# A different order of work in the sort stage of a two-layer decoder kernel

## The chip, the cores and the metric

The kernel runs on one core of a Trainium2 chip. The metric is device microseconds of one execution, and lower is better. The engines are named as in the profile: PE is TensorE (matrix products and transposes), PEld its weight loads, DVE is VectorE, ACT is ScalarE, POOL is GpSimd, and SP is the engine that starts most of the transfers.

## What is computed

8192 tokens of 128 values go through two decoder layers. Each layer is a cross attention and a feed-forward block with experts, all added to a residual. Cut to what matters here:

```python
x = x + _L0_xattn_ref(_layernorm(x), ctx_1024, ...)
x = x + _L0_ffn_ref(_layernorm(x), ...)      # 15 experts, top 3, and a shared expert
x = x + _L1_xattn_ref(_layernorm(x), ctx_1024, ...)
x = x + _L1_ffn_ref(_layernorm(x), ...)      # 16 experts, top 2, and a shared expert

def _L0_ffn_ref(x, gate_w, fc1_w, ...):
    scores = jax.nn.softmax(xt @ gate_w.T, axis=-1)
    topk_w, topk_idx = jax.lax.top_k(scores, 3)
    topk_w = topk_w / (jnp.sum(topk_w, axis=-1, keepdims=True) + 1e-20)
    ...

def _L1_xattn_ref(h, enc, wq, bq, wk, bk, wv, bv, wo, bo):
    k = jnp.einsum('bke,hed->bhkd', enc, wk) + bk[None, :, None, :]
    v = jnp.einsum('bke,hed->bhkd', enc, wv) + bv[None, :, None, :]
    ...
```

## The kernel before

The kernel runs through stages: attention of layer 0, the **sort stage**, the expert pages, attention of layer 1, and the last feed-forward. The change is in the sort stage alone, `expert_sort` with its helper `second_keys`.

The sort stage goes over the tokens in 16 groups of 512 (FG = 16, each with FT = 4 tiles of 128 tokens). One pass g of its loop does three kinds of work side by side:

- **The shared expert of group g**: gate and up products (L1862, L1867), Gelu on ACT (L1940), the product on DVE (`multiply`, L2081), down (L1874), a copy (L1950), four transposes back (`back_y`, L1882) and the residual (`add_residual`, L2088). SP then stores the result (`store`, L1792).
- **The router of group g+1, and the layer norm of group g+2**. SP loads the tokens of group h (`load`, L1788) into a ring of three buffers. DVE takes the statistics (`statistics`, L1992 to L1999), POOL raises the variance to the power -0.5 (`scales`, L2144), and DVE normalises (L2008). PE transposes (L1834) and multiplies with the router's weights (`logits`, L1843). DVE finds the scores (L2018, L2022), the top three (`route_top`) and the marks (`route_marks`, last L2051). PE ranks the marks (`rank`, L1852, L1854). DVE turns the ranks into row numbers (`place_rows`, L2062 to L2074). POOL scatters the rows with 12 indirect transfers per group (L2160).
- **Keys and values of layer 1 for two context chunks**, `now` = 2g and 2g+1. A chunk of 256 context rows c is loaded by SP (L1648), transposed by PE (`turn`, L1663), copied by ACT (L1697), and multiplied to values (`values`, L1671), which DVE places (`place`, L1728) and SP stores (L1651). It is also projected to keys (`project`, L1677), split in a high part (ACT, `high`, L1702) and a low part (DVE, `low`, L1715), spread by PE in two halves (`stack0`, `stack1`, both L1687), staged by ACT (L1710) and stored by SP (L1655). `was` is 2g-1, the chunk that a pass leaves half done for the next one.

Every engine runs its instructions in the order in which the program writes them, so a waiting instruction holds all behind it. That order is written out by hand in the `for g in range(FG)` loops. On PE, `stack0` of `was` stands ahead of the second up product. On SP, the load of tokens for group g+3 waits for the residual of pass g, since it overwrites that buffer, and stands behind the stores of keys and values that are ahead of it in the list. `stage0` of a chunk overwrites the buffer from which the keys of the chunk before are stored, and waits until that store has landed. `turn` of a chunk waits until the values of the chunk before are placed.

Of the kernel before, what the change touches and what calls it, by code (L numbers as in the profile page):

```python
# [26 lines left out]
AG = TILES // AT  # L27
FT = 4
FN = FT * P
FG = TILES // FT  # L30
# [1704 lines left out]
def expert_sort(nc, ctx, held, mem, dram, x_dram, out_dram, x_stored, keys, keys_done):  # L1735

    def sem(name):
        return ctx.enter_context(nc.semaphore("s_" + name))
# [12 lines left out]
    place, pos_ready = sem("place"), sem("pos_ready")  # L1751
# [30 lines left out]
    def sync(sp, at=None):  # L1782
        def load(h):
            if h >= RING:
                sp.wait_ge(added, h - RING + 1)
            for s, v in x_stored(h):
                sp.wait_ge(s, v)
            sp.dma_start(x[:, h % RING], xg[:, h, :, :]).then_inc(x_loaded[h % RING], 16)  # L1788

        def store(g):  # L1790
            sp.wait_ge(added, g + 1)
            sp.dma_start(og[:, g, :, :], xnew[:, g % 2]).then_inc(stored[g % 2], 16)  # L1792

        if at is not None:
            if at == AG - 4:
                sp.dma_start(gateT[:], dram["gateT0"]).then_inc(tables, 16)
                sp.dma_start(wsh[:].rearrange("p b i f -> p (b i f)"), dram["wsh"]).then_inc(tables, 16)
                sp.dma_start(bsh[:], dram["bsh"]).then_inc(tables, 16)
                sp.dma_start(mem.base[:, 0, :], dram["base"]).then_inc(tables, 16)
                sp.dma_start(mem.stage[:, 0:P], dram["tri"]).then_inc(tables, 16)  # L1800
                for h in range(RING):
                    load(h)
            if at == AG:
                keys["sync"](sp, "weights", 0)
                for c in range(2):
                    keys["sync"](sp, "load", c)
            if at == AG - 2:
                sp.wait_ge(values_set, 6)
                for e in range(ne):
                    sp.dma_start(dram["sorted"][e * REGION:e * REGION + FN, :].rearrange("(p t) d -> p (t d)", t=FT),  # L1810
                                 mem.parts[:].rearrange("p u t k d -> p (u t k d)")[:, 0:FN]).then_inc(padded, 16)
            return
        for g in range(FG):
            if g:
                keys["sync"](sp, "store_values", 2 * g - 1)
            keys["sync"](sp, "load", 2 * g + 2)
            if g:
                keys["sync"](sp, "store_keys", 2 * g - 1)
            keys["sync"](sp, "store_values", 2 * g)
            keys["sync"](sp, "load", 2 * g + 3)  # L1820
            keys["sync"](sp, "store_keys", 2 * g)
            store(g)
            if g + RING < FG:
                load(g + RING)
        keys["sync"](sp, "store_values", AG - 1)
        keys["sync"](sp, "store_keys", AG - 1)

    def tensor(pe, at=None):
        def transpose_x(h):
            pe.wait_ge(xn_ready, h + 1)  # L1830
            if h:
                pe.wait_ge(xT_ready, h)
            for t in range(FT):
                last = nc.tensor.transpose(xt_ps[:, t * P:(t + 1) * P], xn[:, h % RING, t, :], mem.ident[:])  # L1834
            last.then_inc(xT_done, 1)

        def logits(h):
            pe.wait_ge(xT_ready, h + 1)
            if h:
                pe.wait_ge(route, ROUTE * (h - 1) + 2)  # L1840
                pe.wait_ge(place, PLACE * (h - 1) + 1)
            for t in range(FT):
                last = nc.tensor.matmul(logit_ps[:, t * 32:t * 32 + nlog], xT[h % 2][:, t * P:(t + 1) * P],  # L1843
                                        gateT[:, 0:nlog], start=True, stop=True)
            last.then_inc(logits_done, 1)

        def rank(h):
            pe.wait_ge(marks_ready, h + 1)
            if h:
                pe.wait_ge(place, PLACE * (h - 1) + 1)  # L1850
            flat = marks[:].rearrange("p t e -> p (t e)")
            nc.tensor.matmul(rank_ps[:, :], tri[:], flat, start=True, stop=False)  # L1852
            for n in range(1, FT + 1):
                last = nc.tensor.matmul(rank_ps[:, n * NE:], ones[:], flat[:, 0:(FT + 1 - n) * NE],  # L1854
                                        start=False, stop=n == FT)
            last.then_inc(ranks_done, 1)

        def gate(g, b):
            pe.wait_ge(xT_ready, g + 1)
            if g or b:  # L1860
                pe.wait_ge(act_done, 2 * g + b)
            nc.tensor.matmul(gate_ps, wsh[:, b, 0, :], xT[g % 2][:], start=True, stop=True).then_inc(gate_done, 1)  # L1862

        def up(g, b):
            if g or b:
                pe.wait_ge(hidden, 2 * g + b)
            nc.tensor.matmul(up_ps, wsh[:, b, 1, :], xT[g % 2][:], start=True, stop=True).then_inc(up_done, 1)  # L1867

        def down(g):
            if g:  # L1870
                pe.wait_ge(yT_ready, g)
            for b in range(2):
                pe.wait_ge(hidden, 2 * g + b + 1)
                last = nc.tensor.matmul(y0[:, :], wsh[:, b, 2, :], hid[:, b], start=b == 0, stop=b == 1)  # L1874
            last.then_inc(down_done, 1)

        def back_y(g):
            pe.wait_ge(yT_ready, g + 1)
            if g:
                pe.wait_ge(added, g)  # L1880
            for t in range(FT):
                last = nc.tensor.transpose(tail[:, t * P:(t + 1) * P], yT[:, t * P:(t + 1) * P], mem.ident[:])  # L1882
            last.then_inc(y_back, 1)

        if at is not None:
            if at == AG:
                transpose_x(0)
            return
        pe.wait_ge(tables, 16 * 5)
        pe.wait_ge(tri_ready, 1)  # L1890
        pe.wait_ge(values_set, 6)
        logits(0)
        for g in range(FG):
            more = g + 1 < FG
            if g == 0:
                rank(0)
            now, was = 2 * g, 2 * g - 1
            if more:
                transpose_x(g + 1)
            gate(g, 0)  # L1900
            if g:
                keys["tensor"](pe, "values", was)
                keys["tensor"](pe, "project", was)
            up(g, 0)
            gate(g, 1)
            keys["tensor"](pe, "turn", now)
            if g:
                keys["tensor"](pe, "stack0", was)
            up(g, 1)
            if more:  # L1910
                logits(g + 1)
            keys["tensor"](pe, "values", now)
            if g:
                keys["tensor"](pe, "stack1", was)
            down(g)
            keys["tensor"](pe, "project", now)
            if more:
                rank(g + 1)
            keys["tensor"](pe, "turn", now + 1)
            keys["tensor"](pe, "stack0", now)  # L1920
            back_y(g)
            keys["tensor"](pe, "stack1", now)
        keys["tensor"](pe, "values", AG - 1)
        keys["tensor"](pe, "project", AG - 1)
        keys["tensor"](pe, "stack0", AG - 1)
        keys["tensor"](pe, "stack1", AG - 1)
# [58 lines left out]
    def vector(dve, at=None):  # L1985
# [129 lines left out]
        for g in range(FG):  # L2115
            more = g + 1 < FG
            now, was = 2 * g, 2 * g - 1
            if g:
                keys["vector"](dve, "place", was)
            multiply(g, 0)  # L2120
            if g:
                keys["vector"](dve, "low", was)
            if g + 2 < FG:
                statistics(g + 2)
            multiply(g, 1)
            if more:
                route_scores(g + 1)
            keys["vector"](dve, "place", now)
            if more:
                route_top(g + 1)  # L2130
                route_marks(g + 1)
            if g + 2 < FG:
                normalise(g + 2)
            if more:
                place_rows(g + 1)
            keys["vector"](dve, "low", now)
            add_residual(g)
        keys["vector"](dve, "place", AG - 1)
        keys["vector"](dve, "low", AG - 1)

    def gpsimd(pool, at=None):
# [10 lines left out]
        for g in range(FG):  # L2152
            pool.wait_ge(pos_ready, g + 1)
            pool.wait_ge(xn_ready, g + 1)
            for t in range(FT):
                if t == 1 and g + 2 < FG:
                    scales(g + 2)
                for k in range(KTOP):
                    col = t * KTOP + k
# [479 lines left out]
```

## Time and profile before

| | us |
|---|---|
| median of three executions | 1801.21 (1799.66 to 1803.11) |
| the profiled execution | 1806.66 |
| its span | 1805.0 |
| sort stage in it, first scatter to last keys store | about 395 to 702 |

The span runs from the first to the last instruction of the core. Over the whole span PE is busy 88%, DVE 71%, ACT 59% and POOL 52%. Those are means over five stages with different limits, so the sort stage has to be read by itself. In it a pass of the loop takes between 18 and 20 us.

### The profile page before, as it was taken

What the parts mean: (1) busy time and instruction counts of PE and PEld (TensorE: products, weight loads), DVE (VectorE), ACT (ScalarE), POOL (GpSimd) and SP (SyncE); (2) the same over time, 40 slices, a digit from 0 to 9 for tenths busy, and PEclk for the clock granted to TensorE, in tenths of its full rate; (3) what the DMA queues carried; (4) which work ended last, traced back from release to release, by engine and by line L of the source; (5) the groups of instructions that cost most, each with busy time, mean ns of one, the idle gap of its engine ahead of it and who ended that gap; (6) DMA issues with size and microseconds to landing.
All of it is one profiled execution on the core that took longest, in us unless ns stands there. A gap on an engine that the chain in (4) does not pass through costs nothing. (4 is left out here: it accounts for less than half of the span.)

```text
span 1805.0 us, 42898 instructions
## 1 busy us (share of the span) xinstructions
PE 1584.3 (88%) x13077; PEld 1229.1 (68%) x13077; DVE 1282.4 (71%) x3581; ACT 1059.8 (59%) x1937; POOL 944.5 (52%) x1075
## 2 busy tenths in 40 slices
PE   7999999977877875999972888888879999999998
PEld 6888888855545553555532777777757777777776
DVE  3999999975665662555433888888767778786875
ACT  3777777744544542555532777677655666656564
POOL 4444444436666673333327777777135656555554
PEclk9999999998888886999985999999989999999999
DMA  2433344445555654667762666676620101010100
GB/s 79 101 94 93 93 103 101 117 151 181 200 191 174 207 195 169 198 208 212 209 176 67 180 190 198 183 199 188 175 68 19 28 26 35 17 35 17 35 12 24
DMA packets 187059, 223.31 MB, mean 124 GB/s; under 512 B 22432, under 2 KB 138784, under 8 KB 186816
## 3 DMA queue, kind: packets, MB, share of 16 engines
q1 hardware_dynamic: 170688, 184.39, 34.0%
q0 software_dynamic: 16256, 37.51, 7.8%
q8 instruction: 56, 0.92, 0.2%
q14 instruction: 59, 0.48, 0.1%
HBM read 117.75 MB, written 87.29 MB: 114 GB/s over the span
## 5 line engine op out<-in xcount | busy, mean ns | idle before, releaser
L1597 POOL TENSOR_TENSOR ff_hl<-probs,ff_hh 128x512 fp32r<-128x512 f32 x128 | 166.5, 1301 | 198.3 <-ACT ff_hh L1301 198.3
L926 POOL DMA_INDIRECT parts<-paged,slot_now x192 | 186.0, 969 | 74.8 <-issue 53.3
L2160 POOL DMA_INDIRECT sorted<-s_xn,s_posu x192 | 185.2, 965 | 64.5 <-issue 56.8
L623 ACT ACTIVATE probs<-probs 128x1024 f32<-128x1024 f32 x128 | 137.3, 1073 | 107.0 <-DVE probs L784 99.8
L463 PE MATMUL bank<-qk,wd 128*128 128x256 f32 x768 | 144.0, 311 | 40.8 <-DVE qk L746 30.4
L489 PE MATMUL bank<-kst,qst 128*128 128x256 f32 x1024 | 164.5, 304 | 8.4 <-DVE probs L784 5.1
L1295 ACT ACTIVATE probs<-bank 128x512 f32<-128x512 f32 x176 | 105.1, 597 | 89.9 <-PE bank L1167 86.2
L489 PEld LDWEIGHTS bank<-kst,qst 128*128 128x128 f32 x1024 | 140.2, 194 | 17.6 <-issue 10.0
L463 PEld LDWEIGHTS bank<-qk,wd 128*128 128x128 f32 x768 | 106.3, 195 | 63.8 <-issue 37.5
L502 PE MATMUL bank<-ident,probs 128*128 128x128 f32 x1024 | 137.0, 277 | 13.2 <-ACT probs L623 12.1
L630 ACT COPY probsT<-bank 128x512 f32<-128x512 f32 x256 | 138.6, 598 | 10.1 <-PE bank L502 5.5
L894 POOL TENSOR_TENSOR probs<-probs,rowmax 128x512 f32<-128x512 f32 x64 | 69.6, 1088 | 119.2 <-DVE rowmax L776 119.2
L502 PEld LDWEIGHTS bank<-ident,probs 128*128 128x128 f32 x1024 | 114.8, 142 | 22.9 <-issue 13.8
L2421 POOL DMA_DIRECT2D p_w<-in_wpage x62 | 35.9, 579 | 155.5 <-issue 155.5
L2348 DVE COPY p_y<-bank 128x512 f32<-128x512 f32 x62 | 42.9, 692 | 101.4 <-PE bank L2279 91.2
L1301 ACT CAST ff_hh<-probs 128x512 fp32r<-128x512 f32 x128 | 79.1, 618 | 60.7 <-DVE probs L1502 34.3
L2319 ACT ACTIVATE probsT<-bank,p_w 128x512 f32<-128x512 f32 x62 | 42.6, 687 | 98.1 <-PE bank L2271 98.1
L1687 PE MATMUL bank<-qk,wd 128*128 128x256 f32 x256 | 61.2, 376 | 42.2 <-DVE qk L1715 39.6
L1495 DVE TENSOR_TENSOR probsT<-bank,probs 128x512 f32<-128x512 f32 x88 | 60.4, 687 | 52.4 <-PE bank L1167 23.2
L518 PE MATMUL bank<-probsT,vst 128*32 128x64 f32 x4096 | 88.9, 224 | 5.9 <-ACT probsT L630 3.7
L1495 DVE TENSOR_TENSOR xcT<-bank,probs 128x512 f32<-128x512 f32 x88 | 60.5, 687 | 46.7 <-PE bank L1167 28.0
L668 ACT CAST qst<-bank 128x256 fp32r<-128x256 f32 x256 | 83.4, 387 | 7.6 <-PE bank L463 7.6
(277 smaller groups left out, 4473.6 us busy)
## 6 DMA issues: line engine op xcount, KB each, us to landing
kst<-kstage SPq DMA_DIRECT2D x128, 128.0 KB
vals<-vst SPq DMA_DIRECT2D x32, 512.0 KB, 3.8
keys<-kstage SPq DMA_DIRECT2D x32, 512.0 KB
kst<-keys SPq DMA_DIRECT2D x128, 128.0 KB
vst<-vals SPq DMA_DIRECT2D x32, 512.0 KB
p_x<-sorted SPq DMA_DIRECT2D x62, 256.0 KB, 2.7
paged<-p_y SPq DMA_DIRECT2D x62, 256.0 KB, 3.6
p_w<-in_wpage POOLq DMA_DIRECT2D x62, 194.0 KB, 3.6
```

Of the source, the lines that this page charges most:

```text
L463: last = nc.tensor.matmul(out, mem.stack[:, i, part, 2 * (n % 2) + jj, :], mem.qk[:, part, i * AN:(i + 1) * AN], start=(part == 0), stop=( ...
L489: last = nc.tensor.matmul(scores[:, j * 256:(j + 1) * 256], mem.qst[:, g.u, j * AT + t, b, :], mem.kst[:, g.u, :, j, t * P + b * S:t * P + ...
L502: last = nc.tensor.transpose(pT_ps[:, hp * P:(hp + 1) * P], mem.probs[:, t, hp * P:(hp + 1) * P], mem.ident[:])
L518: last = nc.tensor.matmul(o_ps[32 * (hp % 4):32 * (hp % 4) + 32, col + b * S:col + (b + 1) * S], mem.vst[:, g.u, (2 * t + b) * HP + hp, :] ...
L623: nc.scalar.activation(mem.probs[:, t, :], mem.probs[:, t, :], ACT.Exp).then_inc(exp_done, 1)
L630: nc.scalar.copy(mem.probsT[:, half, :], pT_ps[:, half * 512:(half + 1) * 512]).then_inc(pT_ready, 1)
L668: last = nc.scalar.copy(mem.qst[:, h.u, 2 * AT * n:2 * AT * (n + 1), b, b * S:(b + 1) * S], src[:, :, b, :])
L926: nc.gpsimd.indirect_dma_start(out=mem.parts[:, h.u, t, k, :], out_offset=None, in_=dram["paged"], in_offset=bass.IndirectOffsetOnAxis(ap= ...
L1295: nc.scalar.activation(activated[:, n], gate_ps[n], act_fn).then_inc(act_done, 1)
L1495: nc.vector.tensor_tensor(product[n], up_ps[n], activated[:, n], ALU.mult)\
L1597: nc.gpsimd.tensor_tensor(hl[b % LAG], hid[:, n], hh[b % LAG].bitcast(F32), ALU.subtract).then_inc(h_lo, 1)
L2160: nc.gpsimd.indirect_dma_start(out=dram["sorted"], in_=xn[:, g % RING, t, :], in_offset=None, out_offset=bass.IndirectOffsetOnAxis(ap=posu ...
```

## The change

In the sort stage, four of the hand-written orders are changed. No instruction is added or taken out.

- PE: `turn` and `stack0` go in front of `rank`; `values` of the second chunk goes behind `rank`, in the same pass. Before, it ran in the next pass behind the first gate product.
- DVE: `low` of the first chunk goes from behind `place_rows` to in front of `normalise`. `statistics` goes in front of `low` of `was`. `place` of the second chunk goes from the head of the next pass to the end of this one.
- SP: `store` and `load` of tokens go in front of the keys store of this pass, and the values store of the second chunk goes from the head of the next pass to behind that load.
- POOL: the power is issued behind six of the twelve scatters, where it was behind three.

```diff
         for g in range(FG):
-            if g:
-                keys["sync"](sp, "store_values", 2 * g - 1)
             keys["sync"](sp, "load", 2 * g + 2)
             if g:
                 keys["sync"](sp, "store_keys", 2 * g - 1)
             keys["sync"](sp, "store_values", 2 * g)
             keys["sync"](sp, "load", 2 * g + 3)
-            keys["sync"](sp, "store_keys", 2 * g)
             store(g)
             if g + RING < FG:
                 load(g + RING)
-        keys["sync"](sp, "store_values", AG - 1)
+            keys["sync"](sp, "store_values", 2 * g + 1)
+            keys["sync"](sp, "store_keys", 2 * g)
         keys["sync"](sp, "store_keys", AG - 1)
...
             if g:
-                keys["tensor"](pe, "values", was)
                 keys["tensor"](pe, "project", was)
             up(g, 0)
...
             keys["tensor"](pe, "project", now)
+            keys["tensor"](pe, "turn", now + 1)
+            keys["tensor"](pe, "stack0", now)
             if more:
                 rank(g + 1)
-            keys["tensor"](pe, "turn", now + 1)
-            keys["tensor"](pe, "stack0", now)
+            keys["tensor"](pe, "values", now + 1)
             back_y(g)
             keys["tensor"](pe, "stack1", now)
-        keys["tensor"](pe, "values", AG - 1)
...
-            if g:
-                keys["vector"](dve, "place", was)
             multiply(g, 0)
+            if g + 2 < FG:
+                statistics(g + 2)
             if g:
                 keys["vector"](dve, "low", was)
-            if g + 2 < FG:
-                statistics(g + 2)
             multiply(g, 1)
...
                 route_marks(g + 1)
+            keys["vector"](dve, "low", now)
             if g + 2 < FG:
                 normalise(g + 2)
             if more:
                 place_rows(g + 1)
-            keys["vector"](dve, "low", now)
             add_residual(g)
-        keys["vector"](dve, "place", AG - 1)
+            keys["vector"](dve, "place", now + 1)
         keys["vector"](dve, "low", AG - 1)
...
             for t in range(FT):
-                if t == 1 and g + 2 < FG:
+                if t == 2 and g + 2 < FG:
                     scales(g + 2)
```

## Rows read from the trace of the kernel before

**Rows 1.** The page's first line.
```profile
span 1805.0 us, 42898 instructions
```
**Rows 2.** Waits by line, 434 to 662 us; total, times, longest, in us.
```profile
DVE s_st L1992 <- DMA s_x<-x: 12.5, 11, 2.0
```
**Rows 3.** Timeline, SP, 400 to 700 us; start, duration, engine, line; L1788 loads tokens.
```profile
412.97 0.96 SPq L1788 DMA_DIRECT2D s_x<-x  x1
...
546.95 0.33 SPq L1655 DMA_DIRECT2D keys<-kstage  x1
547.33 0.43 SPq L1792 DMA_DIRECT2D x<-s_xnew  x1
547.87 0.87 SPq L1788 DMA_DIRECT2D s_x<-x  x1
...
644.34 0.80 SPq L1788 DMA_DIRECT2D s_x<-x  x1
...
688.00 0.33 SPq L1655 DMA_DIRECT2D keys<-kstage  x1
```
**Rows 4.** Timeline, DVE, one pass of the loop; idle time ahead in brackets.
```profile
539.61 0.23 DVE L2051 TENSOR_TENSOR s_marks<-s_pair,s_onehot 128x64 fp32r<-128x64 f32 x1
540.07 1.15 DVE L2008 TENSOR_SCALAR s_xn<-s_x,s_mv,s_rstd 128x128 f32<-128x128 f32 x4
541.25 0.22 DVE L2062 TENSOR_TENSOR s_ranks<-bank,base 128x64 f32<-128x64 f32 x1
...
542.59 0.48 DVE L1715 SCALAR_TENSOR_TENSOR qk<-bank,bqk,qk 128x256 fp32r<-128x256 f32 x1
545.29 0.69 DVE L2088 TENSOR_TENSOR s_xnew<-bank,s_x 128x512 f32<-128x512 f32 x1 [2.23 <-PE bank L1882]
...
553.13 0.87 DVE L1992 BATCH_NORM_STATS2 s_st<-s_x 128x6 f32<-128x128 f32 x4 [1.64 <-DMA s_x<-x]
...
554.56 0.75 DVE L2081 SCALAR_TENSOR_TENSOR probs<-bank,s_bsh,probs 128x512 f32<-128x512 f32 x1
...
555.61 0.85 DVE L1728 TENSOR_TENSOR vst<-bank,bv 64x256 f32<-64x256 f32 x2
...
559.26 0.23 DVE L2051 TENSOR_TENSOR s_marks<-s_pair,s_onehot 128x64 fp32r<-128x64 f32 x1
```
**Rows 5.** Timeline, PE, the same pass.
```profile
540.02 0.59 PE L1854 MATMUL bank<-s_marks,s_ones 128*128 128x64 f32 x4
...
543.21 1.19 PE L1687 MATMUL bank<-qk,wd 128*128 128x256 f32 x4 [2.14 <-DVE qk L1715]
...
551.64 0.71 PE L1687 MATMUL bank<-qk,wd 128*128 128x256 f32 x4 [0.25 <-DVE qk L1715]
552.19 1.02 PE L1867 MATMUL bank<-xcT,s_wsh 128*128 128x512 f32 x2
...
553.93 0.69 PE L1671 MATMUL bank<-wv,oT 128*64 128x64 f32 x16
```
**Rows 6.** Transfers by line, whole execution; count, KB each, median us from issue to landing.
```profile
s_x<-x SPq DMA_DIRECT2D x16, 256.0 KB, 4.9
...
ff_x<-x SPq DMA_DIRECT2D x16, 256.0 KB, 3.1
```
**Rows 7.** Timeline, ACT: a table load in this pass, and the stage's end.
```profile
547.80 1.28 ACT L1940 ACT_TABLE_LOAD   x1
...
693.27 0.58 ACT L1710 CAST kstage<-bank 128x512 fp32r<-128x512 f32 x1 [2.86 <-DMA keys<-kstage]
```
**Rows 8.** Timeline, POOL, the same pass.
```profile
550.26 0.96 POOL L2160 DMA_INDIRECT sorted<-s_xn,s_posu  x1 [0.30 <-issue]
554.71 1.04 POOL L2144 TENSOR_TENSOR s_rstd<-s_veps,minus_half 128x4 f32<-128x4 f32 x1 [3.49 <-DVE s_veps L1999]
```
**Rows 9.** Busy time by stretch; the figure behind POOL's is PE's granted clock.
```profile
537.50:540.50 3.00, 0.73 (x7) 0.61 (x6) 2.82 (x21) 0.63 (x2) 2.25 (x3) 1.00 0.96 376
540.50:547.50 7.00, 4.86 (x21) 4.06 (x21) 3.12 (x12) 1.85 (x4) 5.41 (x6) 0.51 0.27 84
```

## The prediction

> **What bounds the kernel now.** I first took the page's span, 1805.0 us [rows 1], and then left the page, because the change is in one stage whose limit a mean over five stages hides. The table of waits for the middle of the sort stage comes next. It names a transfer among the causes: DVE's statistics wait for the load of tokens 11 times, 12.5 us in all, though no engine there is full [rows 2]. The timelines of one pass then close the circle. Its zero is the end of the marks, 539.61 + 0.23 = 539.84, and times in passes below are counted from there:
>
> - `add_residual` runs from 5.45 to 6.14 [rows 4]. SP then issues the keys store at 7.11, the token store at 7.49 and the load at 8.03 [rows 3].
> - The load lands at 13.29, 5.26 us after its issue, and DVE has idled 1.64 us for it. Statistics, then the second `multiply` at 14.72, `place` at 15.77, and the next marks end at 559.49, which is 19.65 [rows 4].
>
> So the loop is a ring: residual, store, load, landing, statistics, second `multiply`, scores, marks, and then ranks, `low`, `stack0`, `back_y` and the residual again. The first and the last load of tokens, 412.97 and 644.34, lie 12 passes apart [rows 3]: 19.28 us a pass.
>
> PE's clock matters beside it. PE has two gaps near the marks, the second of 2.14 us [rows 5]. It was busy 0.73 of 3.0 us, then its granted clock fell from 1.00 (2.4 GHz) to 0.51 (near 1.2 GHz) for 7 us [rows 9]. In that stretch a `stack0` takes 1.19 us against 0.71 later in the pass [rows 5].
>
> **The first half of the new pass: marks to load.** `low` takes the place of `normalise`, at 540.07, which is 0.23; it takes 0.48 [rows 4] and ends at 0.71. `stack0` follows 0.14 later, as 543.21 follows 542.59 + 0.48 [rows 4, 5], so at 0.85 instead of 3.37. At full clock the instruction behind it starts 0.55 later (551.64 to 552.19) [rows 5]: `rank` at 1.40. It takes 0.72 (0.05 after the marks to 540.02 + 0.59, [rows 5]), so the ranks are there at 2.12; `normalise` (1.15, [rows 4]) is over by 1.9 and hides behind that. `place_rows` starts at 2.16 and frees DVE 1.34 later (541.25 to 542.59, [rows 4]), at 3.50. Meanwhile PE does `values` (0.62 up to the next instruction; a whole one takes 0.69, [rows 5]) and `back_y`. Together they end before 3.5 at full clock, or near 3.7 at half, since `back_y` needed 0.9 between 543.21 + 1.19 and 545.29 there [rows 4, 5]. The residual runs from 3.54 to 4.23, 1.9 us sooner.
>
> `place` of the second chunk comes next on DVE (0.85, [rows 4]) and ends at 5.1. The first `multiply` isn't ready then: PE must still do `stack1`, the transposes and a gate product, ACT a copy, a table load of 1.28 [rows 7] and the Gelu. I put the end of that `multiply` at 7.6, so `place` costs nothing in its new slot. If the cover were gone it would cost 0.85.
>
> On SP nothing is left between the residual and the store. The store goes at 4.26 and the load 0.54 later (547.33 to 547.87, [rows 3]), at 4.80 instead of 8.03. Of these 3.2 us, 1.9 are the earlier residual and 1.3 the keys store and its wait. The values store and the keys store move behind the load. Their data was ready, and what waits for them, the placing two chunks on and the next staging, comes over 6 us later.
>
> **When it lands is not in this trace**, as each such load had 512 KB of keys just in front. Bounds from rows: 3.1 us for a lone load of 256 KB in the last stage [rows 6], and 5.26 as in this pass [rows 3, 4]. I take 3.9: it still has the 256 KB token store in front and the median of 4.9 [rows 6] loses the keys, about 1 us at the rate of 376 GB/s that the core reached [rows 9] (512 KB need 1.4). Landing at 8.70, range 7.9 to 10.1.
>
> The Trainium skill (DMA: Bandwidth & Descriptors, section Anatomy of one DMA) puts a transfer at 2.0 us plus bytes over 436 GB/s, fitted for GpSimd's path. That is an estimate of 2.6 us for this load, 3.2 with the store in front; with it the landing would come at 8.0 and a pass would be 0.7 shorter than below. The row of 4.9 speaks against taking it whole.
>
> **The second half: landing to marks.** Statistics take 1.43 up to the next instruction (553.13 to 554.56, [rows 4]): 10.13. `low` of `was` now stands here, until 10.61. On PE `stack0` of `was` waits for it, and behind that in the queue the second up product, the logits, and `values` of the first chunk. PE idles from its `turn`, about 8.9, to 10.75: a new gap of 1.9 us. Then `stack0`, the up product 0.55 later at 11.30, ending 1.02 on at 12.32 [rows 5]; the second `multiply` at 12.36 instead of 14.72. `values` of the first chunk lies 1.74 behind the up product (552.19 to 553.93) and takes 0.69 [rows 5]: 13.73. DVE's scores end before that. `place` starts at 13.76, and the marks end 3.88 later as before (555.61 to 559.49, [rows 4]): **17.6 us a pass at full clock**, against 19.65 in this pass.
>
> **Half clock.** The gap before `stack0` of `now` shrinks to about 1.5 us, and `turn` now fills part of it, so the two gaps that came together before are now half a pass apart. But the new gap of 1.9 comes with another small one in front. If the clock falls there, `stack0` costs 0.43 more, the up product its own 0.85 again, and `values` up to 0.4: 1.2 where part of them is hit, 1.7 where all are. No row shows a gap pattern like this one. I take the fall in every other pass: +0.6, **18.2 us a pass**; bounds 0 and 1.7.
>
> **GpSimd.** Twelve scatters at 1.26 (0.96 and 0.30) and the power with 0.2 around it make 16.4 us [rows 8], below 17.6, so POOL does not become the bound. It idles 3.49 before the power now, waiting for statistics [rows 8]. Behind six scatters it asks for them near 11.3, when they are done (10.13), and delivers near 12.5, while `normalise` comes at 18.3. Behind three it would have idled 2.6 instead, inside POOL's reserve. Worth nothing either way; if the pass fell to 16.4 it would be worth those 2.6.
>
> **The sum.** 13 passes wait for a load (groups 3 to 15 are loaded): 13 x (19.3 - 18.2) = 14.3. Pass 14 has no load and goes from `multiply` straight on: about 2.0. The end of the stage keeps its own chain, in which ACT waits for keys to land, 688.00 to 693.27, 5.27 us [rows 3, 7], but starts from a residual 1.9 sooner; `values` out of its way gives 0.3. Together 18.5 us. The stages behind start that much sooner and are otherwise unchanged. The profiled execution ran 1806.66 for a span of 1805.0, 5.4 above the median; I take the gain as it is from the median: 1801.2 - 18.5 = 1782.7, **1783 us**.
>
> **The rivals.**
> - *Full clock throughout.* For it: the two gaps stand apart. 13 x 1.7 + 4.2 = 26.3: 1775 us.
> - *The load lands no faster.* The engines' transfers may be shared by what is queued behind just as by what was in front, and the values store is now issued only 0.9 us after it, against 1.9 in this pass. Landing at 9.9 adds 1.2: passes of 18.8 to 19.4, gain 4 to 11: about 1794 us.
> - *The keys ring.* Staging of `now` waits for the keys of `was` to land. These are stored near 15.1 and land 5.27 later, at 20.3; staging wants them at 17.6 + 1.6 = 19.2. The 1.1 us are hidden, since `stack1` behind it isn't due before 20.7. If that store took over 6.5 us, the excess would be added to every pass; at 7.3 the pass would be 18.8 or more: about 1793, and with half clock no change.
> - *Slower: a late load now holds PE.* Before, `stack0` of `was` and the second up product didn't wait for the load, only DVE's statistics did. Now they do. With a landing 5.3 after issue (10.1) and the clock at half behind it in every pass, the pass is 17.6 + 1.4 + 1.7 = 20.7: 13 x 1.4 lost, 4.2 won, about +14: 1815 us. It decides where landing and clock together add over 2.0 us to the 17.6. For it: gaps of 1.5 and 1.9 us where the clock already falls in the traced pass. Against it: both ends must meet.
>
> The Trainium skill (TensorE: Matmul & The Clock Gate, section HAM oscillation) warns that a loop whose matrix work waits for a transfer in each pass can lose its full clock in each pass. That is the slower rival's rule; the rows show one fall in the traced pass as the kernel is.
>
> **How the numbers follow.** Forecast 0.42, full clock 0.20, load no faster 0.18, keys ring 0.06, slower 0.10, and 0.04 that another unmoved step sets the pass and nothing changes. About 0.2% (3.6 us) is what a measurement can tell from no change. The load and keys cases give part of their chance to "same". Faster 0.80, same 0.09, slower 0.11. The range takes in full clock with a landing a little sooner, and the slow side of the unshifted load: 1771 to 1800.
>
> **What would show it.** The residual 1.9 us sooner after the marks, the load issued about 0.6 after it, and landing 3.9 later, show the first half. DVE's wait for the load should stand near 1 us, PE's wait for `low` of `was` near 1.9 instead of 0.25, and the wait of POOL for statistics should be gone. The second `multiply` should stand near 12.4 after the marks and passes near 18.2. Wrong would be: a landing of 5 us, half clock behind `stack0` of `was` in most passes, or ACT waiting for keys so long that `stack1` is late.

## The result and the profile after

| | before | after |
|---|---|---|
| median, 8 executions each | 1801.41 us (1799.66 to 1804.92) | 1786.09 us (1780.69 to 1794.42) |
| span of the profiled execution | 1805.0 us | 1779.0 us |

The ratio is 0.992, with a 95% interval of 0.9904 to 0.9936: faster by 15.3 us at the median. The profiled execution is the fastest of its eight (1780.69 us, against 1786.09 at the median), so its trace shows more gain than the median has. The executions now spread over 14 us, where those of before spread over 5.

The first line of the page after:

```profile
span 1779.0 us, 42898 instructions
```

The waits in the middle of the sort stage answer to [rows 2]; total, times, longest. First four more of the kernel before, 434 to 662 us:

```profile
DVE vst L1728 <- PE bank L1671: 34.4, 13, 3.7
PE bank L1687 <- DVE qk L1715: 30.4, 24, 2.3
DVE s_xnew L2088 <- PE bank L1882: 26.4, 12, 2.2
...
DVE probs L2081 <- PE bank L1867: 7.8, 13, 0.6
```

Then the kernel after, 434 to 645 us (lines behind the edits have moved up by two to five):

```profile
DVE probs L2078 <- PE bank L1865: 48.6, 22, 3.6
...
PE bank L1687 <- DVE qk L1715: 37.2, 23, 2.1
...
POOL sorted L2155 <- DVE s_posu L2071: 24.7, 11, 3.9
...
ACT kstage L1710 <- DMA keys<-kstage: 8.5, 4, 2.2
...
DVE s_st L1989 <- DMA s_x<-x: 2.9, 5, 0.7
...
POOL s_rstd L2139 <- DVE s_veps L1996: 0.4, 1, 0.4
```

DVE's wait for the load fell from 12.5 us to 2.9. Its waits of 34.4 us for the values product and 26.4 for the transposes ahead of the residual are no longer among the long ones. What grew is DVE's wait for the up products of PE (L1865), from 7.8 to 48.6 us, and PE's wait for `low` (L1715), from 30.4 to 37.2. GpSimd no longer waits for the statistics but for the row numbers.

SP after: the first and the last load of tokens, and between them the store and load of one pass, then values and keys. They answer to [rows 3].

```profile
408.74 0.44 SPq L1788 DMA_DIRECT2D s_x<-x  x1
...
426.00 0.45 SPq L1788 DMA_DIRECT2D s_x<-x  x1
...
534.66 0.38 SPq L1792 DMA_DIRECT2D x<-s_xnew  x1
535.15 0.44 SPq L1788 DMA_DIRECT2D s_x<-x  x1
535.63 0.54 SPq L1651 DMA_DIRECT2D vals<-vst  x1
536.22 0.45 SPq L1655 DMA_DIRECT2D keys<-kstage  x1
...
624.46 0.44 SPq L1788 DMA_DIRECT2D s_x<-x  x1
```

From 408.74 to 624.46 are 12 passes of 17.98 us, against 19.28 before [rows 3].

DVE after, in the pass from 421.30 us. It is the only one of the 12 that follows no fall of the clock closely and holds none, and the shortest. It answers to [rows 4].

```profile
421.07 0.23 DVE L2048 TENSOR_TENSOR s_marks<-s_pair,s_onehot 128x64 fp32r<-128x64 f32 x1
421.62 0.48 DVE L1715 SCALAR_TENSOR_TENSOR qk<-bank,bqk,qk 128x256 fp32r<-128x256 f32 x1
424.80 0.68 DVE L2085 TENSOR_TENSOR s_xnew<-bank,s_x 128x512 f32<-128x512 f32 x1
...
429.26 0.87 DVE L1989 BATCH_NORM_STATS2 s_st<-s_x 128x6 f32<-128x128 f32 x4 [0.22 <-DMA s_x<-x]
430.66 0.47 DVE L1715 SCALAR_TENSOR_TENSOR qk<-bank,bqk,qk 128x256 fp32r<-128x256 f32 x1
432.89 0.75 DVE L2078 SCALAR_TENSOR_TENSOR probs<-bank,s_bsh,probs 128x512 f32<-128x512 f32 x1 [1.75 <-PE bank L1865]
434.31 0.86 DVE L1728 TENSOR_TENSOR vst<-bank,bv 64x256 f32<-64x256 f32 x2
437.89 0.22 DVE L2048 TENSOR_TENSOR s_marks<-s_pair,s_onehot 128x64 fp32r<-128x64 f32 x1
```

With the end of the marks (421.30) as zero: residual 3.50, load issued 4.70, landed by 7.96, second `multiply` 11.59, `place` 13.01, next marks 16.81. And this is what PE does where a fall of the clock hits the pass, after:

```profile
518.79 0.38 PE L1663 MATMUL bank<-ident,ctx 128*128 128x128 f32 x2
521.10 0.71 PE L1687 MATMUL bank<-qk,wd 128*128 128x256 f32 x4 [1.92 <-DVE qk L1715]
...
526.70 2.95 PE L1872 MATMUL bank<-probs,s_wsh 128*128 128x512 f32 x4
```
```profile
521.50:528.50 7.00, 7.00 (x36) 5.02 (x35) 3.75 (x22) 2.71 (x4) 5.56 (x7) 0.54 0.22 71
```

PE had stood idle 1.92 us for `low`, and in the 7 us from 521.5 the granted clock is 0.54, near its lower level of 1.2 GHz, although PE is busy in all of them. That pass took 18.74 us. In the 12 passes from 421 to 638 us the clock fell nine times. That is less half clock than the kernel before has. In the lines below, the middle of the loop before and then after, the granted clock is the third figure from the end, 0.85 and 0.89:

```profile
434.00:662.00 228.00, 178.96 (x1046) 122.04 (x1046) 140.32 (x670) 107.06 (x177) 148.71 (x155) 0.85 0.55 191
```
```profile
434.00:640.00 206.00, 163.89 (x1001) 114.17 (x997) 133.50 (x645) 101.28 (x170) 146.33 (x151) 0.89 0.59 204
```

### The profile page after: what moved, and what is told of

The parts are those of the page before. It is cut to its first block and busy times, and to the rows that moved or that the text cites. A ratio compares the mean times of both kernels' runs of the same rounds, so it can differ in the third digit from the quotient of the medians.

```text
span 1779.0 us, 42898 instructions
## 1 busy us (share of the span) xinstructions
PE 1568.3 (88%) x13077; PEld 1223.5 (69%) x13077; DVE 1280.8 (72%) x3581; ACT 1058.3 (59%) x1937; POOL 945.8 (53%) x1075
## 5 line engine op out<-in xcount | busy, mean ns | idle before, releaser
L463 PE MATMUL bank<-qk,wd 128*128 128x256 f32 x768 | 144.3, 311 | 40.6 <-DVE qk L746 29.8
L502 PEld LDWEIGHTS bank<-ident,probs 128*128 128x128 f32 x1024 | 115.9, 143 | 23.9 <-issue 13.8
L1301 ACT CAST ff_hh<-probs 128x512 fp32r<-128x512 f32 x128 | 79.1, 618 | 60.7 <-DVE probs L1502 34.4
L2343 DVE COPY p_y<-bank 128x512 f32<-128x512 f32 x62 | 42.9, 692 | 99.9 <-PE bank L2274 91.3
L1687 PE MATMUL bank<-qk,wd 128*128 128x256 f32 x256 | 51.4, 328 | 50.9 <-DVE qk L1715 48.0
L1710 ACT CAST kstage<-bank 128x512 fp32r<-128x512 f32 x64 | 37.5, 586 | 96.8 <-PE bank L1687 83.7
```

The lines of the kernel that those rows point to most:

```text
L463: last = nc.tensor.matmul(out, mem.stack[:, i, part, 2 * (n % 2) + jj, :], mem.qk[:, part, i * AN:(i + 1) * AN], start=(part == 0), stop=( ...
L502: last = nc.tensor.transpose(pT_ps[:, hp * P:(hp + 1) * P], mem.probs[:, t, hp * P:(hp + 1) * P], mem.ident[:])
L1301: nc.scalar.copy(hh[b % LAG], hid[:, n]).then_inc(h_hi, 1)
```

## The experiments

All of them change only the orders of the sort stage, except where a product is done twice. Those timed together form a group, and each ratio is to the kernel before in the same group, whose median was between 1799.9 and 1802.5. A few us between two versions of different groups are less sure than the same within one.

**Again.** The changed kernel unaltered.

> The changed kernel once more, unaltered. My theory: the passes differ only by where the granted clock falls to half, so the time again spreads over several us between executions while the kernel before spreads over less; about 1786 us, and passes of 16.8 us at full clock and near 18.7 us where a fall hits them, as in the first trace. The rival, that the spread is in another stage: the sort stage then takes the same time as in the first trace, and the difference lies elsewhere.

Measured: 1789.09 us (1777.90 to 1795.67), ratio 0.9929 (0.9901 to 0.9957). The profiled execution had a span of 1788.6, 9.6 longer than the first trace's. Its 12 passes took 18.36 us instead of 17.98, which is 4.6 us; its single passes lie between 16.90 and 20.93. The longest has both a load that landed 5.33 us after issue and a fall of the clock. So about half of the difference is in those passes. Another 2.1 us lie in front of the first marks (393.31 against 391.21), and 2.1 behind the stage, where nothing was changed. Both theories hold in part.

**The swap of two steps on DVE.**

```diff
+            if g:
+                keys["vector"](dve, "low", was)
             if g + 2 < FG:
                 statistics(g + 2)
-            if g:
-                keys["vector"](dve, "low", was)
```

> The changed kernel with statistics put back behind low of the chunk left over, on DVE. Theory: in the changed kernel PE's stack0 and second up product wait for the load of tokens through DVE's queue (1.9 us a pass). Without that the second multiply comes 1.3 to 1.8 us sooner, until GpSimd's 16.4 us a pass is the bound: 13 passes at about 16.7 instead of 18.0, so 15 to 18 us less than the changed kernel, near 1770 us. Rival, that the pass is set by PE's half clock and the keys: no more than 4 us less.

Measured: **1765.75 us**, 0.9806 (0.979 to 0.9822), 4 us below the expected 1770; the spread is 3 us again. 12 passes took 16.73 us. DVE and PE in this version:

```profile
532.06 0.47 DVE L1715 SCALAR_TENSOR_TENSOR qk<-bank,bqk,qk 128x256 fp32r<-128x256 f32 x1
...
532.45 0.86 DVE L1989 BATCH_NORM_STATS2 s_st<-s_x 128x6 f32<-128x128 f32 x4
...
532.68 0.71 PE L1687 MATMUL bank<-qk,wd 128*128 128x256 f32 x4
533.23 1.02 PE L1865 MATMUL bank<-xcT,s_wsh 128*128 128x512 f32 x2
```

`stack0` starts 0.15 after `low` and with no idle time of PE in front; PE's waits for `low` fell to 23.9 us (434 to 625 us). So one of the orders of the change costs it 20 us, and 23 against the 1789.09 of the same group: `statistics` in front of `low`.

**The order on SP alone**, on the kernel before.

```diff
-            keys["sync"](sp, "store_keys", 2 * g)
             store(g)
             if g + RING < FG:
                 load(g + RING)
+            keys["sync"](sp, "store_keys", 2 * g)
```

> The kernel before, with one edit: on SP the token store and load stand ahead of the keys store of the pass. PE, DVE and GpSimd keep the old orders. Theory of the ring: the load is issued 0.6 instead of 1.9 us after the residual's end and lands in under 4 us instead of 5, so DVE's wait for it (11 times, 12.5 us) goes away; but the second multiply then waits for the up product behind stack0, so a pass gains 1.1 to 1.5 us: 1783 to 1787 us. Rival, that the PE and DVE orders are what won: under 5 us gained, above 1796 us.

Measured: 1796.83 us, 0.9976 (0.9964 to 0.9988). The rival's number came, not mine: 3.5 us gained. The wait for the load is gone from the list of waits, but passes still take 18.73. DVE's wait for the values product (L1671), 34.4 us before, is still there and a little longer:

```profile
DVE vst L1728 <- PE bank L1671: 37.8, 16, 3.8
```

**The keys store back in front of the load**, on the changed kernel.

```diff
+            keys["sync"](sp, "store_keys", 2 * g)
             store(g)
             if g + RING < FG:
                 load(g + RING)
             keys["sync"](sp, "store_values", 2 * g + 1)
-            keys["sync"](sp, "store_keys", 2 * g)
```

> The changed kernel with the keys store of the pass back in front of the token store and load, on SP. Theory: the keys are staged some 1.1 us after the residual's end, and 512 KB then go ahead of the load, so it lands about 2.3 us later; PE's stack0 waits behind it, so a pass grows by near 2 us: 26 us lost, about 1811 us, slower than the kernel before. Rival, that the order on SP doesn't matter: within 4 us of 1786.

Measured: 1834.1 us, 1.0178 (1.0153 to 1.0203): **slower than the kernel before**, and by more than I wrote. Passes took 22.27. DVE starts on the load 10.5 to 12.3 us after the marks, where it did so at 8.0 to 10.3 in the changed kernel, so the expected 2.3 us are about there. Half clock comes on top. One pass, and then the middle of the loop:

```profile
484.21 0.87 DVE L1989 BATCH_NORM_STATS2 s_st<-s_x 128x6 f32<-128x128 f32 x4 [2.57 <-DMA s_x<-x]
...
486.24 1.19 PE L1687 MATMUL bank<-qk,wd 128*128 128x256 f32 x4 [3.97 <-DVE qk L1715]
487.23 1.91 PE L1865 MATMUL bank<-xcT,s_wsh 128*128 128x512 f32 x2
```
```profile
434.00:690.00 256.00, 185.52 (x1003) 126.90 (x1003) 132.64 (x628) 103.79 (x172) 147.04 (x152) 0.81 0.49 167
```

PE stands 3.97 us, and then works at half clock. Over the stretch the clock is 0.81, where it is 0.89 in the changed kernel.

**The same with the swap undone**: keys in front, `low` in front of `statistics`.

> The slow version (keys store in front of the load, 1834 us) with one more edit: statistics behind low, so that PE doesn't wait for the load. The load still lands near 11.2 us after the marks. Theory: the damage came from DVE's order, which made PE wait for the late load and lose its clock; now only the second multiply and the scores wait: passes of 17.6 to 18.2 instead of 22.3, about 1786 us. Rival, that the late load alone sets the pass: passes of 20 us and more, above 1810 us.

Measured: 1770.66 us, 0.9823 (0.9799 to 0.9848), 15 us below what I wrote, with passes of 17.0. The load stands behind the keys store as in the 1834 us version, and DVE waits 12 times for it, 14.1 us. Yet it costs only 5 us against the 1765.75 above. The two edits don't add up: the late load costs 5 us where PE doesn't wait for it and 48 us where it does.

**GpSimd's power behind three scatters**, on the changed kernel and on the faster one.

```diff
-                if t == 2 and g + 2 < FG:
+                if t == 1 and g + 2 < FG:
```

> The changed kernel with GpSimd's power back behind three scatters. Theory: GpSimd has about 1.5 us of reserve in a pass of 18.0 (16.4 of work), asks for the statistics 3.8 us sooner, idles there for them and makes it up by idling less for the row numbers; nothing else moves: within 4 us of the changed kernel, 1783 to 1791 us. Rival, that the power's place matters: 1 to 2 us a pass, 1800 us or more.

> The faster version (statistics behind low) with the power behind three scatters. A pass there takes 16.7 us and GpSimd's own work 16.4, so its reserve is 0.3 us. Theory: the wait for the statistics only shifts the scatters into the next pass, by about 2.4 us, once; within 3 us of 1766. Rival, that the reserve counts in each pass: 2 us a pass, 1780 us or more.

Measured: 1781.05 us (1772.84 to 1793.69) with ratio 0.989 (0.9854 to 0.9926), and 1762.79 us with 0.9797 (0.9773 to 0.9821). The first is 2 us below the range that I gave, the second at its edge. Both intervals overlap those of the versions with six, 0.992 and 0.9806, so no effect of the move shows; if there is one, six is the slower place, by 3 to 5 us at the medians. GpSimd does wait for the statistics again, 11.9 us in 11 passes in the first of the two:

```profile
POOL s_rstd L2139 <- DVE s_veps L1996: 11.9, 11, 2.6
```

and the wait for row numbers, 20.7 us in the changed kernel between 434 and 640 us, is 1.2 here. The idle time moved.

**The second gate product twice**, into the same bank, on the changed kernel and on the faster one.

```diff
         def gate(g, b):
             ...
+            if b:
+                nc.tensor.matmul(gate_ps, wsh[:, b, 0, :], xT[g % 2][:], start=True, stop=True)
             nc.tensor.matmul(gate_ps, wsh[:, b, 0, :], xT[g % 2][:], start=True, stop=True).then_inc(gate_done, 1)
```

> The changed kernel with the second gate product done twice into the same bank: 0.86 us more of PE work a pass, in the gap before stack0 of the chunk left over, where PE idles 1.9 us. The result is the same. Theory: it is this gap that lets the granted clock fall (9 falls in 13 passes); with half of it filled the falls get rarer and passes go towards 17.0, so 5 to 12 us less than 1786 although PE does more. Rival, that the clock costs nothing here, or that the gap isn't what decides: 1786 us or more, since the second Gelu comes 0.9 us later.

> The faster version (statistics behind low, 1766 us) with the second gate product done twice. Theory: without the wait for the load PE has no gap there, so the 0.86 us of extra work is no longer free: it delays turn, stack0 and the up product in each pass, 16 times up to 0.86 us, less what a rarer fall of the clock gives back: 1766 to 1778 us. Rival, that filling helps wherever it stands: under 1762 us.

Measured: 1778.97 us, 0.988 (0.9859 to 0.9902), on the changed kernel: 7 us below its median, with more work, and the spread shrank to 5 us. The stretch from 434 to 640 us, where the changed kernel's clock was 0.89, first of this version, then of the changed kernel with the power behind three scatters, which has no filler:

```profile
434.00:640.00 206.00, 166.10 (x1087) 113.30 (x1088) 138.98 (x663) 107.11 (x180) 149.65 (x154) 0.98 0.61 209
```
```profile
434.00:640.00 206.00, 158.01 (x1065) 109.72 (x1065) 139.18 (x663) 106.62 (x178) 150.90 (x155) 0.97 0.61 211
```

Eleven passes in a row with the filler lie between 17.18 and 17.86 us, where the changed kernel's go up to 19.13. But the clock can be as high without it: the version with the power behind three scatters had 0.97 in its trace although PE stood as long for `low`,

```profile
523.30 0.71 PE L1687 MATMUL bank<-qk,wd 128*128 128x256 f32 x4 [2.05 <-DVE qk L1715]
```

and its median, 1781.05, taken in the same group, is only 2 us above. So a trace of 0.89 against one of 0.98 doesn't show what the filler does. The mean granted clock of whole executions says more: 0.962 to 0.966 in all five with the filler, 0.952 to 0.960 in the 14 of the changed kernel, and 0.950 to 0.963 in the six with the power moved. The filler makes a high clock regular. That this is because it fills the gap is likely and not shown, and so is a gain of more than 2 us.

On the faster version the same work costs 7 us: 1772.77, 0.9854 (0.9834 to 0.9873), again across groups. There the load doesn't hold PE.

**One part of the change alone**, on the kernel before: PE does `turn` and `stack0` in front of `rank`, and DVE does `low` in front of `normalise`. Nothing else.

```diff
+            keys["tensor"](pe, "turn", now + 1)
+            keys["tensor"](pe, "stack0", now)
             if more:
                 rank(g + 1)
-            keys["tensor"](pe, "turn", now + 1)
-            keys["tensor"](pe, "stack0", now)
             back_y(g)
...
+            keys["vector"](dve, "low", now)
             if g + 2 < FG:
                 normalise(g + 2)
             if more:
                 place_rows(g + 1)
-            keys["vector"](dve, "low", now)
```

> The kernel before, with one part of the change: PE does turn and stack0 in front of rank, and DVE does low in front of normalise. Statistics, values, place, SP and GpSimd keep their old orders. Theory: the residual comes 1.9 us sooner after the marks and the load with it, and PE doesn't wait for that load; so this part alone gives more than the whole change: 13 passes of 17.8 instead of 19.3, 1775 to 1782 us. Rival, that values and place in their new slot are needed for it: under 10 us gained, above 1791 us.

Measured: **1757.0 us**, 0.9767 (0.975 to 0.9784): 42.9 us less than the kernel before in its group (1799.86), and 29 less than the whole change. The rival falls, and my 1775 was too careful as well. 12 passes took 15.94 us. A pass of it on DVE and SP:

```profile
530.38 0.23 DVE L2051 TENSOR_TENSOR s_marks<-s_pair,s_onehot 128x64 fp32r<-128x64 f32 x1
...
530.93 0.48 DVE L1715 SCALAR_TENSOR_TENSOR qk<-bank,bqk,qk 128x256 fp32r<-128x256 f32 x1
...
534.10 0.69 DVE L2088 TENSOR_TENSOR s_xnew<-bank,s_x 128x512 f32<-128x512 f32 x1
```
```profile
520.26 0.78 SPq L1788 DMA_DIRECT2D s_x<-x  x1
...
535.70 0.97 SPq L1788 DMA_DIRECT2D s_x<-x  x1
```
```profile
524.41 0.87 DVE L1992 BATCH_NORM_STATS2 s_st<-s_x 128x6 f32<-128x128 f32 x4 [0.72 <-DMA s_x<-x]
```

The residual starts 3.49 after the marks (534.10 less 530.61), as in the whole change. The load is issued 5.09 after them (535.70) instead of 8.03, since the keys in front of it are staged sooner too, and DVE starts on it 4.15 after the issue (520.26 to 524.41), where it took 5.26 before. That is 4 us sooner in all, of which I had counted about two.

GpSimd waits for nobody in this version. The list of its waits between 434 and 625 us has one line, the short pauses between its own scatters:

```profile
POOL sorted L2160 <- issue: 42.3, 143, 0.3
```

Its 192 scatters start from 394.67 to 651.96, which is 16.2 us for the twelve of a group and a power. The passes take less, so GpSimd falls 0.2 to 0.3 us further behind in each. Its last scatter starts 8.4 us behind the end of the last residual (642.84 + 0.69) and only 0.5 ahead of the last keys store (652.44).

**That part with the order on SP, and that part with the swap on DVE.**

> The version with only turn, stack0 and low moved (1757 us), plus the token store and load ahead of the keys store on SP. Theory: DVE still waits for the load there, 9.3 us in 10 passes, so a load issued 0.6 us sooner and without 512 KB in front ends that wait, but the keys then land later and hold ACT, as in the other versions: 1753 to 1759 us, no clear gain. Rival, that the wait for the load is the last thing in the ring: 7 to 9 us less, 1748 to 1750 us.

> The version with only turn, stack0 and low moved (1757 us), plus statistics in front of low of the chunk left over. Theory: the same single swap that took 20 us on the changed kernel and 63 us where the load was late makes PE wait for the load here too; the load lands 4.2 us after an issue that stands behind the keys store, so it costs 2 to 4 us a pass: 1785 to 1810 us. Rival, that the swap only hurts together with the moved values and place: within 5 us of 1757.

Measured: 1756.07 us, 0.9725 (0.9705 to 0.9745), for the first. The median is 0.9 us below that of the part alone; the two ratios' intervals (0.9705 to 0.9745 and 0.975 to 0.9784) lie just apart, but they were measured in different groups whose kernel before differed by 2.7 us, so I count it as no clear gain. DVE's wait for the load fell there from 9.3 us to 4.2 and passes took 15.8, but GpSimd again needed 16.2 a group and its last scatter ended 3.3 us later than in the part alone (656.2 against 652.9). In that trace the loop also began 2.9 us later (first marks 394.53 against 391.59). That GpSimd now helps to bound the stage fits this but is not shown, as no run makes its work shorter. For the second 1808.66 us, 1.003 (1.0015 to 1.0045): one swap of two neighbours turns a gain of 43 us into a loss of 6. Its passes took 20.53:

```profile
PE bank L1687 <- DVE qk L1715: 55.3, 25, 4.1
...
DVE s_st L1992 <- DMA s_x<-x: 21.5, 12, 2.5
```

## Why the prediction was right, and where it missed

The time was in the range and 3 us above the forecast; the passes were predicted at 18.2 us and took 17.98. The order of events in a pass came as forecast, but two terms of the 18.2 were off and offset each other, which is luck: the one pass at full clock took 16.81, not 17.6, and the price of half clock, put at 0.6 a pass, was 1.2 (17.98 less 16.81).

- **Residual 1.9 us sooner.** Right at full clock: 3.54 was forecast, 3.50 measured. Where PE's clock had fallen the residual came at 4.4 (529.54 to 533.94), only 1.1 sooner. `down` then takes 2.95 instead of 1.88, ACT's `high` is late, and `low` waits for it. My price of half clock had `stack0`, the up product and `values` in it, but not this, so it is a missed item of 0.9 us.
- **Load issued at 4.80, landing in 3.9.** 4.70 and 3.26 in the full-clock pass, 3.63 in the one at 535.15. With a landing at 7.96 instead of 8.70 the pass of 17.6 becomes 16.86, and 16.81 was measured. The load was mis-sized by 0.6 us. The rival of a load that lands no faster falls. The estimate from the Trainium skill (DMA: Bandwidth & Descriptors, Anatomy of one DMA), 3.2 us with the store in front, was nearer to the traced 3.26 to 3.63 than my 3.9, though one load in the second trace took 5.33.
- **The new gap of PE, 1.9 us.** Right in size (1.92 at 521.10). Its effect on the clock was too small in the sum: nine falls in 12 passes, where I had put one in every other pass, and a fall could cost more than `stack0`, the up product and `values`, as `down` shows. That this gap causes the falls is argued, not shown. The kernel before, which has its long gap near the marks instead, has the lower clock (0.85 against 0.89), and one trace with a gap of 2.05 us has 0.97.
- **The slower rival.** The mechanism is shown and the point at which it decides was right in kind: a landing near 11.2 us after the marks instead of 8 to 9, with half clock behind it, gave 1834 us. In the change itself the load was early enough. What I didn't weigh was the same thing on the gaining side: the 1.9 us gap stood in my sum as a cost among others, and I did not ask what the pass would be without it. The swap that makes it cost 20 us on the changed kernel.
- **Keys ring.** ACT does wait for keys, but at the other staging than the one that I worked out: the store at 536.22 lands about 5.4 later, and `stage0` of the chunk left over was due at 541.5. "Over 6 us later" was the wrong step, by 0.7 us: it was 5.3. In the traced pass it costs 0.1, as `stack0` itself, started at 540.80, ended at 541.5:

```profile
541.68 0.59 ACT L1710 CAST kstage<-bank 128x512 fp32r<-128x512 f32 x1 [2.10 <-DMA keys<-kstage]
```

ACT waited for keys 4 times in the first trace, 8 times in the second.
- **GpSimd.** The move shows no worth, as said. Its work is 16.2 us a group rather than 16.4. It is no floor for a single pass, as the part alone ran 12 passes at 15.94 while GpSimd fell behind, but the stage can't end before its last scatter. My sentence that the move would be worth 2.6 at a pass of 16.4 is not borne out at 16.6, where three scatters did no harm.
- **The sum.** 18.5 us forecast, 15.3 measured at the median. The first trace shows 26.0, the second 16.4. Of the 26.0, 22.6 lie ahead of the first page's load (711.2 to 688.6) and 3.4 behind it, where nothing was changed. One trace and the median differ here by more than the error of the sum.

In the version of 1834 us PE waited for `low`, and `low` stood on DVE behind the wait for the load: 62.6 us in 23 waits between 434 and 690 us, the longest 4.2. The granted clock of that stretch was 0.81. The Trainium skill (TensorE: Matmul & The Clock Gate, HAM oscillation) warns of just such a loop, whose matrix work waits for a transfer in each pass, and these runs agree.

What the moved `values`, `place` and values store are worth can be read from two runs that differ in nothing else. The faster version with the power behind three scatters has them in the new place, 1762.79 us and 0.9797 (0.9773 to 0.9821); the part alone with the order on SP has them in the old one, 1756.07 and 0.9725 (0.9705 to 0.9745). The intervals lie apart, though the groups differ, so the move costs about 7 us. Why is not settled. The late keys are a candidate: ACT waits for them 13.7 us in the first of the two (434 to 640 us) and 7.9 us in the second (434 to 625 us).

## What to carry to other kernels

When a step that waits for a transfer is moved forward in an engine's hand-written order, list what another engine expects from the steps behind it; here DVE's statistics in front of a 0.5 us subtraction made PE wait for a load. Take a package of moves apart even when it wins: three of its steps (`turn` and `stack0` on PE, `low` on DVE) gave 43 us alone, and the rest gave back 28 of them. A transfer that arrives late may be nearly free (5 us) or very dear (48 us), depending on one neighbour in a queue.

## What was not expected of the hardware

Extra matrix work in PE's gap did not make the program slower: 1778.97 us against 1786.09 without it, and 1781.05 in the same group with only the power moved. All five executions had a mean clock of 0.962 or more. The same 256 KB load, from issue to landing, took 3.5 us at the median of the changed kernel's 16 loads, with only its store in front. With 512 KB of keys in front as well it took 4.9 in the kernel before and 4.3 in the part alone. Single ones took up to 6.1.
